# A GRU with a pipelined FFN: loops written out, second quantisation moved by half a step or more, two pairs of waits reordered

**Trace summary.** The page is one execution under the profiler, slowest core; times in us unless marked ns, Lnnn a source line. Parts: engine busy times, 40 slices in busy tenths (PEclk is TensorE's granted clock), DMA queues, the critical chain, the costliest instruction groups (busy, mean ns, idle before and its releaser), DMA issues.

```text
span 1677.3 us, 59477 instructions
## 1 busy us (share of the span) xinstructions
PE 1453.8 (87%) x23095; PEld 1151.2 (69%) x23095; DVE 882.2 (53%) x5010; ACT 732.9 (44%) x3393; POOL 240.9 (14%) x649
## 2 busy tenths in 40 slices
PE   7888888888888888888888888888888886999998
PEld 7667767676767676767676767676767674676675
DVE  5566555555555555555555655565555553122222
ACT  2244444444444444444444444444444443443433
POOL 2311111111101010111111111111111112111111
PEclk9999999999999999999999999999999998999999
DMA  4100000000000000000000000000000011010000
GB/s 151 44 29 12 12 13 12 13 12 13 12 13 12 13 12 13 12 13 12 13 12 13 12 13 12 13 12 13 12 13 12 13 34 32 1 51 26 25 26 25
DMA packets 33377, 33.72 MB, mean 20 GB/s; under 512 B 3249, under 2 KB 30645, under 8 KB 33078
## 3 DMA queue, kind: packets, MB, share of 16 engines
q1 hardware_dynamic: 33078, 29.53, 5.6%
HBM read 21.13 MB, written 8.39 MB: 18 GB/s over the span
## 4 chain that ended last, share of the span: by engine, by line
PE 52%; issue 14%; ACT 13%; DVE 13%; POOLq 4%; POOL 3%; DVEq 0%; DMA 0%; SPq 0%; ACTq 0%
PE bank L447 49%; DVE rh_hi L1244 5%; ACT tr L960 4%; ACT u_t L922 3%; DVE h L1262 2%; ACT u_t L917 2%; ACT cand_keep L968 2%; PE bank L852 2%; DVE h L1264 1%; POOLq L421 1%; POOL st L425 1%; ACT hp_hi L973 1%; PE bank L522 1%; DVE yo L1216 1%; POOL st L412 1%
## 5 line engine op out<-in xcount | busy, mean ns | idle before, releaser
L447 PEld LDWEIGHTS bank<-h,wpart 128*128 128x128 f16 x7112 | 261.5, 105 | 156.7 <-DVE h L1262 145.4
L447 PE MATMUL bank<-h,wpart 128*128 128x8 f16 x7112 | 325.9, 169 | 29.2 <-DVE h L1262 25.6
L447 PE MATMUL bank<-x_blk,wx 128*128 128x128 f32 (+2 forms) x816 | 284.3, 457 | 7.9 <-DMA wx<-in_Wh 7.9
L447 PE MATMUL bank<-rh_hi,wpart 128*128 128x8 f16 x4064 | 190.6, 170 | 109.8 <-DVE rh_hi L1244 109.8
L447 PEld LDWEIGHTS bank<-rh_hi,wpart 128*128 128x128 f16 x4064 | 147.7, 106 | 152.8 <-DVE rh_hi L1244 152.8
L447 PE MATMUL bank<-h_lo,wpart 128*128 128x8 f16 x3556 | 230.9, 171 | 3.1 <-DVE h_lo L1267 3.1
L970 ACT ACTIVATE half_ring<-h 128x16 f32<-128x16 f32 x512 | 111.4, 217 | 249.2 <-DVE h L1264 249.2
L447 PEld LDWEIGHTS bank<-x_blk,wx 128*128 128x128 f32 x816 | 208.2, 318 | 14.4 <-DMA wx<-in_Wh 7.9
L1262 DVE TENSOR_TENSOR_SCAN h<-zero_z,cand_keep 128x32 f16<-128x32 f32 x512 | 116.2, 227 | 192.9 <-ACT cand_keep L968 184.6
L968 ACT ACTIVATE cand_keep<-bank 128x16 f32<-128x16 f32 x512 | 93.6, 183 | 225.6 <-PE bank L447 225.6
L447 PEld LDWEIGHTS bank<-h_lo,wpart 128*128 128x128 f16 x3556 | 164.3, 106 | 9.3 <-DVE h_lo L1267 4.5
(11 more groups left out here) (164 smaller groups left out, 2351.2 us busy)
## 6 DMA issues: line engine op xcount, KB each, us to landing
x_blk<-in_xT SPq DMA_DIRECT2D x33, 128.0 KB, 2.2
xt<-in_xrows SPq DMA_DIRECT2D x32, 128.0 KB, 2.1
mixed<-xo SPq DMA_DIRECT2D x32, 128.0 KB, 1.7
out<-result SPq DMA_DIRECT2D x8, 512.0 KB, 2.9
x<-mixed SPq DMA_DIRECT2D x12, 256.0 KB, 4.0
hm<-in_qT SPq DMA_DIRECT2D x6, 256.0 KB
hm<-in_scT SPq DMA_DIRECT2D x12, 128.0 KB
x<-in_w1T SPq DMA_DIRECT2D x1, 1024.0 KB, 7.7
```

What stands on the lines that cost most here:

```text
L447: return pe.matmul(o, l, r, start=start, stop=True, skip_group_check=True)
```

**Timings so far.**

| what | value |
|---|---|
| time, median of 3 (lowest to highest) | 1676.71 us (1676.66 to 1678.21) |
| profiled execution: its own time, its span | 1679.05 us, 1677.3 us |
| busy: PE, PEld, DVE, ACT, POOL | 87%, 69%, 53%, 44%, 14% |
| chain that ended last: PE, issue, ACT, DVE, POOL with POOLq | 52%, 14%, 13%, 13%, 7% |
| instructions | 59477 |
| granted TensorE clock | 0.995 of full speed |

**Reference program.**

```python
x = x + ffn0(gru(x, cond_1024))
x = x + ffn1(cond1(x, cond_1024))

# gru: 512 steps, each needs the h of the one before
z = sigmoid(concat(x_t, h) @ Wz + bz)
r = sigmoid(concat(x_t, h) @ Wr + br)
h_cand = tanh(concat(x_t, r * h) @ Wh + bh)
h_new = (1 - z) * h + z * h_cand                 # the output of the step
h_next = tanh(h_new @ Wp + bp) if every 4th step else h_new

# ffn0: bitlinear(256 -> 1024), gelu, bitlinear(1024 -> 256)
xn = x * rsqrt(mean(x * x) + 1e-6)
scale = 127 / clip(max(abs(xn)), 1e-5)
xq = clip(round(xn * scale), -128, 127) / scale  # the second quantisation: of 1024 columns
out = xq @ ternary(w).T + b

# cond1: a modulated 256 x 256 product for each of the 8 sequences
# ffn1: three residual blocks of linear, layernorm, gelu, linear (dequantised weights plus low rank)
```

**Change tried.** The hardware loops of all engines become Python loops, so their bodies are written out and every wait is against a constant. On VectorE, the late one of two waits is named first before `rh_hi` and before `h`; the register that held the step count there is gone. ScalarE's scaling of the second quantisation (`T2`), VectorE's rounding (`Q2`) and copy of the transposed halves, and TensorE's transposes (`TQ2`) get later places.

```diff
@@ SyncE
-            with sp.Fori(0, NPAIR - 2) as j:
+            for j in range(NPAIR - 2):
@@ GpSimd
-            with pool.Fori(0, NBLK) as n:
+            for n in range(NBLK):
                 stats(n, 0, D)
                 stats(n, 1, H)
-            with pool.Fori(0, B // 2 * 3) as n:
+            for n in range(B // 2 * 3):
@@ TensorE
-            TQ2 = {13: range(4), 14: (4, 5), 15: (6, 7)}
+            TQ2 = {14: range(4), 15: range(4, 8)}
...
-            with pe.Fori(1, NPAIR) as j:
+            for j in range(1, NPAIR):
                 iteration(j, False)
@@ ScalarE
-            T2 = [(12, 0), (12, 1), (13, 0), (13, 1)]
+            T2 = [(12, 1), (13, 0), (13, 1), (14, 0)]
...
-            with act.Fori(1, NPAIR) as j:
+            for j in range(1, NPAIR):
                 iteration(j, False)
@@ VectorE
-            Q2 = [(12, 1), (13, 0), (13, 1), (14, 0)]
+            Q2 = [(13, 0), (13, 1), (14, 0), (15, 0)]
...
-                if at == (13, 1):
+                if at == (14, 1):
                     dve.wait_ge(fs["TQ2"], 2 * n + 1)
                     dve.tensor_copy(q2T[:, 0:4, :], ...).then_inc(fs["EV2d"], 1)
...
-            now_reg = dve.alloc_register("step_count")
-
             def iteration(j, peeled):
...
+                    dve.wait_ge(tr_ok, now)
                     if first:
                         dve.wait_ge(half0_ok, 1)
                     elif s % CHUNK == 0:
                         dve.wait_ge(phalf_ok, q)
                     else:
                         dve.wait_ge(ring_ok, now - 1)
-                    if not peeled:
-                        dve.reg_mov(now_reg, now)
-                        now = dve.snap(now_reg)
-
-                    dve.wait_ge(tr_ok, now)
                     dve.scalar_tensor_tensor(rh_hi[:, :, :], ...).then_inc(rhh_ok, 1)
...
+                    dve.wait_ge(cand_ok, now)
                     dve.wait_ge(kz_ok, now)
-                    dve.wait_ge(cand_ok, now)
                     dve.tensor_tensor_scan(h16[:, :], ...).then_inc(hh_ok, 1)
...
-            with dve.Fori(1, NPAIR) as j:
+            for j in range(1, NPAIR):
                 iteration(j, False)
```

**Estimate beforehand.** The prediction took the recurrence's handovers between TensorE, ScalarE and VectorE as the bound. Its terms: 1676.7 - 51 - 22 - 36 - 2 + 5 = 1571 us; 1572 us likeliest, range 1560 to 1596, 0.97 for faster by over 0.2%.

**After the run.** The kernel now needs 6.0% less time.

The kernel after takes 1576.84 us (median; 1576.60 to 1577.15), the kernel before beside it 1677.20 us: a ratio of 0.9401, with a 95% interval of 0.9385 to 0.9417, or 100.4 us less. The profiled execution spans 1575.1 us, against 1677.3 us.

What follows compares the result with a forecast made beforehand.

Steps and rivals of the forecast that it cites:

- The back edges: At the loop's 14 back edges TensorE stands still mid-step, 50.9 us in all; straight code should not: minus 51 us.
- The rival that straight code would stop for its code more often: TensorE's instruction fetch: some 45 pauses of 3.6 us instead of 14 add 112 us, ending near 1680 us; slower given 0.02.
- The wait for GpSimd's scale: In slot 12 ScalarE waits 0.88 us before the candidate; later places save 0.73 us x 31 blocks: minus 22 us.
- The order of the waits at h: On VectorE, late wait first lets `h` follow `cand` after 0.21 to 0.22 us: 0.07 us x 512 steps, minus 36.
- The order at r*h: On VectorE, `rh_hi` gains from the turned order of waits in the first iteration, about 2 us.
- The term that was too small: TensorE's slots 14 and 15 each take two more transposes beside the inputs' product: 0.15 us a block and more, plus 5 us.

**Why the prediction was right, and which term was too small.**

The time, 1576.8 us, lies in the forecast range of 1560 to 1596 us and 5 us above the forecast 1572. (The time of a variant is given here as its ratio to the kernel before on the same chip, times 1677.2 us.) The main cause of the gain of 100.4 us is the removal of the hardware loops' back edges: with the loops alone put back the kernel took 1634 us, 57 us more. Of two waits ahead of the new h, naming the late one first is worth 32 us (1609 us without it); moving the second quantisation is worth 11.5 us net (1588 us without it). The three add up to 101 us.

**The back edges.** The forecast was minus 51 us, from 14 stops of TensorE of about 3.6 us in the middle of a step. They are gone: in the starts of `h` (the instruction that makes the new state of a step) the 14 edges cost 51.5 us before and nothing after. While one lasts, TensorE has its input ready and waits on no other engine. The rival that straight code would stop for its code more often, 45 times and not 14, did not come true: after the change the trace has no such wait of TensorE from 100 to 1300 us, and the instruction queue moves less, 2.97 against 3.49 MB. What TensorE stood for is its own code, as far as the trace can tell: in each of the 14 stops exactly one 16 KB packet of that queue (q8) starts, 0.3 to 0.7 us after the stop begins, out of a rhythm of about 7 us, and in straight code they stay 5.6 to 8.4 us apart. (That rival was also priced too low. With all 45 pauses the forecast's own terms give 1571 + 45 x 3.6 = 1733 us; 112 us is what 31 further pauses add, while the sum had already taken the 14 off.) The Trainium skill, Runtime: NRT & Kernel Launch, Instruction fetch mechanics, says that instructions are prefetched in sequence only, and that a taken branch whose target is not in the current window has to fetch it first. By that rule a long loop pays at each back edge and straight code does not, and the trace agrees: 14 stops with the loop, none without.

**The wait for GpSimd's scale.** The forecast was 0.73 us in each block of 16 steps, minus 22 us. ScalarE stood 0.88 us for the scale ahead of the candidate; half a step later it stands for nothing, and the step to slot 12 (slots are the steps of a block, counted from 0; a step is taken from the start of `h` in the slot before to that in its own) goes from 3.85 to 3.01 us, of which 0.07 belongs to the order of waits: 0.77 us a block. With the old places put back 0.75 us returned. This was right.

**The order of the waits at h.** VectorE waits for an early and a late event before the new h, and the late one is now named first. The forecast was 0.07 us in each of 512 steps, minus 36 us. `h` now starts 0.22 us after the tanh ahead of it in place of 0.29, the ordinary step is 2.18 us in place of 2.25, and turning the order back there alone costs 32 us. This was right, and a little less than forecast because in two of sixteen steps TensorE holds the path and an earlier `h` gains nothing. The trace shows how it acts: the wait named second is a separate instruction of 0.021 us, and h starts 0.044 us after its end. Naming the early wait second lets that instruction pass long before the late event, and h itself waits for the late one.

**The order at r*h.** The forecast saw a gain of 2 us in the first iteration only, and that fits: there `rh_hi` (r*h) comes 0.27 us after the start of the tanh `tr` in place of 0.32, on average, 1.7 us in 32 steps. What it did not price is what the line is for: in the hardware loop before, a register instruction stood between the two waits and carried the early one, so no separate wait was left and `rh_hi` came 0.21 us after `tr`. Straight code has no such instruction. With the early wait first at both places it took 1646.5 us, 70 us more than the kernel after and 37 more than with that order at h alone: there `rh_hi` comes 0.29 us after `tr`. Written-out loops without the new order there would have given most of their gain back. So the two parts belong together, though the trace before against that after shows no difference at `rh_hi`.

**The term that was too small.** For the transposes moved into slots 14 and 15 of TensorE the forecast added 5 us (0.15 us a block and a little more). It is 12: the steps to slots 15 and 0 are 0.20 and 0.19 us longer than with the old places, times 31 blocks. This is the step that failed. It was taken as a rounding allowance for two more transposes in each of two slots, without following what stands behind them: the product of the inputs, which has to be begun before the products of h can. Before, the products of h began 0.28 us after `h` in these slots as in the others, with no idle time of TensorE recorded between: they were just in time. In slot 14 it is the count: with two transposes moved forward to slot 13 its step fell from 2.38 to 2.19 us and the kernel took 1570.5 us (ratio 0.9364 against 0.9401), 6 us less. In slot 15 the rounding in the same slot, which ends too late, is enough by itself: with only the last two transposes left there the step to slot 0 stayed at 3.26 us, and that kernel gained nothing (ratio 0.9410). With the same two transposes there but their rounding a slot earlier, as at the old places, that step takes 3.07 us.

**What was not in the sum.** Before, the step to slot 7 of each iteration's second block took 2.51 us, 0.27 more than its neighbours; VectorE paused 0.16 us on "issue" between the two scans of h. In straight code it takes 2.18 us. That is 4 us more gain. It went with the loop, but the kernel with the loops put back shows no such step at slot 7; its small excesses lie elsewhere and add up to 3.6 us. Why a given place in the body is hit stays open.

The terms by the traces: 51.5 (edges) + 33 (0.068 us in 480 steps) + 23 (slot 12) + 4 (slot 7) - 12 (slots 15 and 0) + 3 (first iteration) = 102.5 us, and the spans differ by 1677.3 - 1575.1 = 102.2 us; between the medians it is 100.4 us.

**What to carry to other kernels.**

In a chain of dependent short steps, look for waits on "issue" of the engine that carries the chain: if they come once an iteration, write the loop out, and check the instructions that fall away with the loop, as one of them may have been hiding the cost of something else (here the order of two waits, 37 us). Where a VectorE instruction waits for two others, name the late one first. Before moving filler work into a gap, look at what stands behind it in the same gap, and at when its own inputs are ready: the end of the last filler sets the price, not its length.

**What the hardware showed that was not expected.**

- One back edge of the loop stops TensorE for 3.3 to 4.2 us (28 edges of two kernels) although a body is 32 steps long. It happens at every one of the 14 edges of a run, and each time one 16 KB packet of instructions is moved within the stop.
- Two waits ahead of one VectorE instruction cost 0.07 us more when the early one is named first (0.29 against 0.21 to 0.22 us from the start of the tanh), with constants in both cases. The wait named second is an instruction of its own, 0.021 us long, and VectorE's work starts 0.044 us after it; the wait named first is carried by the working instruction itself. With a register instruction between the two, that one carries the early wait, and the cost was not there. No run put the register instruction back by itself in straight code.
- GpSimd's chain of small operations for the scale, from its first to the start of its last, took 842.26 - 838.19 = 4.07 us in the hardware loop and 750.73 - 746.74 = 3.99 us in straight code with the same places: a loop's body runs very nearly as fast.
